# Attention with a prior: moving the V product behind the third chunk of scores, and a second buffer for an unread output

**Profiler page.** One profiled execution on the slowest core, in us unless ns is written; L12 is line 12 of the kernel. 1 busy time (PEld: TensorE's weight loads), 2 busy tenths in 40 slices (PEclk: granted clock), 3 DMA queues, 4 the chain that ended last, 5 costly groups with the idle time before them and its releaser, 6 DMA issues. The chain is left out here.

```text
span 5859.7 us, 163148 instructions
## 1 busy us (share of the span) xinstructions
PE 5389.9 (92%) x67020; PEld 2947.4 (50%) x67148; DVE 4808.9 (82%) x9925; ACT 4282.5 (73%) x8522; POOL 2102.4 (36%) x1631
## 2 busy tenths in 40 slices
PE   8888888888889888898888899999999999999999
PEld 2222222222222222222222688888788788888787
DVE  6888888888888888888885788888776788888776
ACT  3888888888888888888888477777433677777433
POOL 1001002211012101021000598989211789988222
PEclk8999999999999999999999999999999999999999
DMA  2011101111001101011100345545200454544211
GB/s 82 22 30 38 34 23 34 45 36 36 29 27 43 41 28 36 27 43 43 29 21 10 94 113 114 116 112 114 65 11 7 99 114 112 116 114 112 65 55 47
DMA packets 262906, 342.28 MB, mean 58 GB/s; under 512 B 45664, under 2 KB 165520, under 8 KB 262160
## 3 DMA queue, kind: packets, MB, share of 16 engines
q1 hardware_dynamic: 262160, 331.84, 22.7%
HBM read 104.14 MB, written 33.55 MB: 23 GB/s over the span
## 5 line engine op out<-in xcount | busy, mean ns | idle before, releaser
L657 ACT ACTIVATE a_pr<-a_w,a_expscale 128x512 f32<-128x512 f32 x4096 | 2500.1, 688 | 396.8 <-PE a_w L543 252.5
L809 DVE TENSOR_REDUCE a_mx<-a_b 128x1 f32<-128x512 f32 x2688 | 1731.8, 685 | 279.4 <-PE a_b L528 263.3
L543 PE MATMUL a_w<-a_qp,a_kp 50*32 50x512 f16 x16384 | 1326.2, 382 | 199.1 <-ACT a_pr L657 189.4
L563 PE MATMUL a_po<-a_pr,a_v 128*17 128x512 f32 x8192 | 1082.0, 600 | 169.9 <-ACT a_pr L657 95.2
L528 PE MATMUL a_b<-a_kp,a_qp 48*32 48x512 f16 x16384 | 1143.7, 381 | 10.2 <-DVE a_mx L809 5.4
L807 DVE CUSTOM_DVE_ANT_0 a_junk<-a_b,a_gw 128x512 bf16<-128x512 f32 x1408 | 966.1, 686 | 182.9 <-PE a_b L528 140.6
L528 PEld LDWEIGHTS a_b<-a_kp,a_qp 48*32 48x32 f16 x16384 | 335.5, 90 | 1092.4 <-issue 936.3
L1697 POOL TENSOR_TENSOR l_p<-l_p,l_rc 128x512 f32<-128x512 f32 (+1 forms) x512 | 721.7, 1437 | 28.3 <-DVE l_rc L1595 28.2
L543 PEld LDWEIGHTS a_w<-a_qp,a_kp 50*32 50x32 f16 x16384 | 360.4, 90 | 698.8 <-ACT a_pr L657 662.6
L1485 ACT ACTIVATE l_p<-l_S,l_nm 128x256 f32<-128x256 f32 (+1 forms) x1024 | 470.9, 470 | 203.8 <-DVE l_nm L1587 203.8
L1339 PE MATMUL l_G<-l_wqkv,l_hT 128*128 128x512 f32 x2304 | 602.9, 406 | 9.5 <-DVE l_hT L1538 8.2
(11 more groups left out here) (259 smaller groups left out, 8502.2 us busy)
## 6 DMA issues: line engine op xcount, KB each, us to landing
l_qs<-l_qT SPq DMA_DIRECT2D x512, 128.0 KB, 2.3
l_kh<-l_kT SPq DMA_DIRECT2D x512, 128.0 KB, 2.4
l_kl<-l_kT SPq DMA_DIRECT2D x256, 128.0 KB, 2.4
a_qp<-q_parts SPq DMA_DIRECT2D x128, 128.0 KB, 2.8
a_kp<-k_parts SPq DMA_DIRECT2D x128, 128.0 KB, 3.1
l_tab<-in_rotary SPq DMA_DIRECT2D x128, 128.0 KB, 2.4
a_xc<-in_x SPq DMA_DIRECT2D x28, 512.0 KB, 3.8
q_parts<-raw SPq DMA_DIRECT2D x32, 256.0 KB, 2.1
```

Of the source, the lines that this page charges most:

```text
L543: m = eng.matmul(bk[32 * r:32 * r + 32, :], kp[s][HALF:HALF + DEEP + 2, o:o + 32], qp[s][HALF:HALF + DEEP + 2, c * 512:c * 512 + 512], sta ...
L563: m = eng.matmul(po[32 * j:32 * j + DA + 1, :], v[b % 2][:, kb, h, :], pr[(2 * n + j // 2) % NP][:, (j % 2) * 512:(j % 2) * 512 + 512], st ...
L657: eng.activation(pr[(2 * n + c // 2) % NP][:, o:o + 512], banks[i], ACT.Exp, scale=expscale[:, :]).then_inc(s_free[i], 1)
L809: t = eng.tensor_reduce(mx[g % 2][:, qb, c:c + 1], banks[i], X, ALU.max)
```

**Starting point.**

- Median of three runs: 5873.68 us
- The profiled execution, its own time: 5861.54 us
- Its span in the profile: 5859.7 us
- TensorE busy (PE): 5389.9 us, 92%
- VectorE busy (DVE): 4808.9 us, 82%
- ScalarE busy (ACT): 4282.5 us, 73%
- GpSimd busy (POOL): 2102.4 us, 36%
- Idle of the exponential (L657) before it starts: 396.8 us
- Idle of the plain row maximum (L809): 279.4 us
- Idle of the maximum with the prior (L807): 182.9 us

**Reference program.**

```python
Q, K, V = (split_heads(layernorm(x) @ W.T + b) for W, b in ...)     # (4, 16, 2048, 16)
scores = einsum('bhqd,bhkd->bhqk', Q, K) / 4
scores = scores + prior_lambda * gaussian_mask(2048)                # the kernel keeps it within 59 tokens
attn = softmax(scores)
out = einsum('bhqk,bhkd->bhqd', attn, V)
x = x + out @ Wo.T + bo
# then: x + _L0_ffn_ref(layernorm(x)), two layers of local attention and feed-forward
```

**Change tried.** The V product of the step before is issued behind chunk 2 instead of behind chunk 1. The unread sums of the maximum with the prior go into two buffers in turn, and such an instruction waits for the last but one of its kind instead of the last.

```diff
-    junk = sb("junk", [128, 512], BF16)
+    junk = [sb(f"junk{i}", [128, 512], BF16) for i in range(2)]
...
             for c in range(4):
                 pass1(n, c)
                 pass2(n, c)
-                if c == 1:
+                if c == 2:
                     pv(n - 1)
...
             if -512 - BAND < o < 128 + BAND:
-                if junk_of:
-                    dve.wait_ge(*junk_of.pop())
+                if len(junk_of) > 1:
+                    dve.wait_ge(*junk_of[-2])
                 junk_of.append((s_free[i], k))
-                t = eng.tensor_tensor_reduce(junk[:, :], banks[i], gw[:, o + WIDE0:o + WIDE0 + 512], 1.0, LOWEST, ALU.add, ALU.max, mx[g % 2][:, qb, c:c + 1])
+                t = eng.tensor_tensor_reduce(junk[len(junk_of) % 2][:, :], banks[i], gw[:, o + WIDE0:o + WIDE0 + 512], 1.0, LOWEST, ALU.add, ALU.max, mx[g % 2][:, qb, c:c + 1])
```

**Outcome.** The kernel now needs 3.5% less time.

The changed kernel takes 5674.15 us (median of four runs, 5668.67 to 5676.69) against 5878.88 us (four runs, 5863.72 to 5888.06) for the kernel before in the same series: a ratio of 0.9653, with a 95% interval of 0.963 to 0.9676, or 204.7 us less. In the later series of the experiments the kernel before took 5862.93 to 5864.16 us in the median, which puts the gain nearer 190 us. The forecast was 5625 us, 5560 to 5710.

The account below looks back on a forecast made before the run. The prediction took a loop through ScalarE, the V product and the next chunk to bound plain steps: 2.81 to about 2.5 us. Counting 0.25 us a step, 250 us in all, it forecast 5625 us, 5560 to 5710 eight times in ten.

Parts of the forecast that it names:

- a loop through ScalarE and TensorE: Plain step before: exponentials 2 and 3 about 1.3 us, V product 0.99, next chunk to its exponential 0.50; step 2.81.
- the new loop: V product behind chunk 2: TensorE's 1.76 us and the last exponential's 0.69, about 2.45 us; plain steps about 2.5.
- The mis-sized term: TensorE issuing column chunk 2 ahead of the V product in a plain step: about 0.22 us.
- The others: Remaining TensorE terms of the shorter loop: V product 0.99 us, chunk 3 to its exponential 0.50 us.
- The allowance for the rest: Units, head changes, statistics and VectorE's load take part of 0.31 us a step, leaving 0.25, or 250 us.
- The part on the buffers: VectorE's maxima with the prior: second buffer removes 0.15 to 0.2 us in three steps of eight, otherwise near 2.7 to 2.8.
- the next floor: VectorE behind the loop: four maxima 2.45 us; busy 849 to 859 of 1000 us, some 2.7 us per mean step.
- 2.42 us of ScalarE: ScalarE's four exponentials in a plain step, taken as 2.42 us of work beside the loop's 2.45.
- The way to the slow side: V product directly ahead of chunk 3 may delay the last exponential; 0.1 us a step would give 5975 us; slower 0.04.

**Why the prediction was right, and which terms were off.**

**The main cause.** The kernel went from 5878.88 to 5674.15 us because the V product no longer stands between the last exponential of a step and column chunk 2, which takes that exponential's bank (the column chunks, four a step, share a ring of three PSUM banks). A plain step (one without other work) fell from 2.83 to 2.59 us on average. With the V product moved behind chunk 2 and nothing else changed, the kernel took 5669.46 us against 5864.16; with the two buffers alone it took 5865.42. The move is the whole gain.

**The loop was read rightly.** The prediction said that no engine filled the step of 2.81 us, that a loop through ScalarE and TensorE did, and that behind chunk 2 the V product would lie in a shorter one. The places bear this out: behind chunk 0 an undisturbed step takes 3.48 us (6548.31 us in all), behind chunk 1 2.81, behind chunk 2 2.56, and behind chunk 3 again 2.56 (5678.44 us in all). In the old order the loop held two exponentials (chunks 2 and 3, 1.27 us), the product behind them and then chunk 2, as in this step before the change:

```profile
1593.27 2.42 ACT L657 ACTIVATE a_pr<-a_w,a_expscale 128x512 f32<-128x512 f32 x4 [0.39 <-PE a_w L543]
...
1594.59 1.05 PE L563 MATMUL a_po<-a_pr,a_v 128*17 128x512 f32 x8 [0.18 <-ACT a_pr L657]
...
1595.59 0.40 PE L543 MATMUL a_w<-a_qp,a_kp 50*32 50x512 f16 x4
...
1596.08 1.26 ACT L657 ACTIVATE a_pr<-a_w,a_expscale 128x512 f32<-128x512 f32 x2 [0.39 <-PE a_w L543]
```

From the start of exponential 2 to the V product are 1.32 us, to column chunk 2 another 1.00, and to its exponential 0.49: 2.81. In the new order the loop holds one exponential (0.69), one chunk, the product (1.00) and 0.49 to the next exponential. Moving the product later still only shifts the same loop by a chunk, since every column chunk waits for the exponential three places back in the ring of three banks.

**Its length was put too low.** The prediction gave the new loop 2.45 us and the plain step about 2.5. It measured 2.56 to 2.63, and 2.59 on average. The mis-sized term is the time from the start of column chunk 2 to the start of the V product: taken as 0.22 us, it is 0.32 us, and 0.39 where the chunk has the prior's matmuls. The others held: 1.00 us for the product and 0.49 to the exponential, taken as 0.99 and 0.50. So plain steps fell by 0.234 us (2.828 to 2.594) and not 0.31.

**The allowance for the rest was about right, for a partly different reason.** The prediction took 0.25 us a step and 250 us in all, 0.31 less an allowance for VectorE's load. That 0.25 lies near the 0.234 of plain steps is partly luck, since these fell short through the loop and not through VectorE. Over 1023 intervals 0.234 us would be 239 us; 193 came. The missing 46 us went in the steps with units of other work (projections, values, pieces of the output product) and those behind them, which together fell 65 us short; the changes of head and turns of the maxima gave 19 of it back. An interval with a projection became longer, 4.12 to 5.19 us, 51.4 us over 48 of them, and the intervals behind units gave 28 us more than their share. The trace after shows how:

```profile
1807.35 1.92 PE L471 MATMUL a_w<-a_hT,a_wq 128*32 128x512 f32 x16
...
1807.51 0.69 ACT L657 ACTIVATE a_pr<-a_w,a_expscale 128x512 f32<-128x512 f32 x1 [0.21 <-PE a_w L546]
...
1809.35 0.78 ACT L639 ACTIVATE a_tmp<-a_w,a_sbq,a_unit_of 128x512 f32<-128x512 f32 x1 [1.15 <-PE a_w L471]
...
1810.02 0.77 ACT L640 ACTIVATE raw<-a_w,a_sbq,a_unit_of 128x512 f16<-128x512 f32 x1
...
1810.85 0.40 PE L543 MATMUL a_w<-a_qp,a_kp 50*32 50x512 f16 x4 [0.81 <-ACT raw L640]
```

With the V product just ahead of it, the projection (1.92 us) begins when ScalarE has one exponential left, and ScalarE then stands still for 1.15 us; next TensorE waits 0.81 us for ScalarE's second copy, because column chunk 2 needs the projection's bank and the V product now stands behind that chunk. With the V product put back behind chunk 1 in just those steps that wait was gone in all but one step and the kernel took 5659.87 us, 14 us less: what the projection's intervals gave back, 62.7 us, the steps behind them took again but for 11. With a fourth column bank, taken from the rows, the wait was gone, the kernel took 5588.59 us, and the projection's intervals were at 4.10 us.

**The part on the buffers was wrong.** The prediction said that without the second buffer three steps of eight would stay near 2.7 to 2.8 us. The wait is real: 0.84 us from start to start against 0.61 with two buffers. But with a single buffer plain steps averaged 2.60 us, the same as with two. The step that failed is the taking of VectorE's worst step as a bound of its own. Averaged over eight steps VectorE needs 2.53 us (an estimate from the spacings 0.61 and 0.84), less than the loop's 2.59, and four row banks let it average. In a kernel with three row banks, where a maximum lies in the loop, taking the second buffer away cost 26.7 us (5588.59 to 5615.24).

**VectorE is the next floor, as the prediction had it.** With half of the V product left out, the plain step was 2.43 us behind chunk 2 and 2.46 behind chunk 1, and VectorE then takes four maxima in 2.40 us without a pause. The prediction also measured its 2.45 us against 2.42 us of ScalarE, but that is the time from the first start to the last end of four exponentials; their starts lie 0.58 us apart, 2.31 us a step. TensorE's 94% of busy time was no bound of the plain step: in nearly every such step of the changed kernel it waits 0.17 to 0.24 us for ScalarE.

**The way to the slow side did not open.** The strongest risk that the prediction named was that chunk 3, now directly behind the V product, would make the last exponential wait longer. ScalarE does wait there, but 0.20 us where it was 0.39. No run was slower than before except with the V product behind chunk 0, or behind chunk 1 with a row bank given to the columns.

**A faster kernel than both.** The changed kernel, with the V product behind chunk 2 but with four column banks and three row banks, takes 5588.59 us, 0.9534 of the kernel before (0.9517 to 0.9551) and 86 us under the changed one.

**What to carry to other kernels.**

When no engine is full, write down the loop that closes from one step to the next, instruction by instruction with its latencies, and ask which consumer stands in program order ahead of work that needs none of its data; here moving one such consumer by one place in the order was worth 3.4% by itself, and moving it once more nothing. A consumer that waits for the last of several results is worth trying behind the chunk that waits for the same release anyway. Whether a wait on a busy engine costs anything depended here on its average against the loop, not on its worst step, as long as the ring ahead of it was deep enough. And one bank more on the ring that other work shares can add to the gain of a good order, even if it is taken from the other ring: 86 us with the V product behind chunk 2, though behind chunk 1 the same exchange cost 69.

**What the runs showed that was not expected.**

- A start of the V product 0.32 us behind the start of a column chunk, and not the 0.21 to 0.22 us at which chunks follow each other. The row chunk and the column chunk of the same number start 0.01 us apart, while the chunk behind the V product starts 0.98 us behind it (0.56 behind a halved one).
- A maximum with the prior that waits for the one ahead of it on the same engine starts 0.84 us behind it instead of 0.61: 0.23 us for that wait. The Trainium skill, "VectorE: DVE Perf Modes", section "The DRAIN you can't avoid", says that for eight copies in a row "the semaphore costs nothing extra here"; these maxima with the prior read PSUM and have an accumulator read behind each, and for them the measurement says otherwise.
- With the V product halved, TensorE's mean granted clock (1.0 stands for 2.4 GHz) fell from 0.993 to 0.977 and 0.973 in kernels that were faster; with the V product behind chunk 0, where TensorE waited most, it was 0.967.
